# Key projection of a tile's first rows moved from the block stage into the attention's last slots, and weight conversions moved among slots

## The diff under test

The key projection of tile 0 (four times three matmuls) is taken out of the block's list. It is issued by TensorE in the attention's slots 64 to 67, three matmuls at the end of each slot's list, into the first score bank, which is the same bank of PSUM as the block's first one. In the token stage the pieces 2 to 5 of the block's weights are each converted a slot later, or, seen by slots, the piece of slot 10 is done in slot 14 and the order kept.

```diff
-    BLOCK = (8, 9, 10, 11, 12, 13)
+    BLOCK = (8, 9, 11, 12, 13, 14)
...
+            def keys_ahead(t):
+                w = bass.ts(t, P)
+                if t == 0:
+                    pe.wait_ge(s_masked, U - 1)
+                    pe.wait_ge(blk.lo, blk.PIECES)
+                    pe.wait_ge(ahead.x_lo, 1)
+                mm = product(pe, S_bank[0][:], (ahead.XT_h[:, w], ahead.XT_l[:, w]), (blk.chunk(blk.W_h, blk.KEYS)[:, t], blk.chunk(blk.W_l, blk.KEYS)[:, t]), t == 0, t == DT - 1)
+                if t == DT - 1:
+                    mm.then_inc(ahead.k_done, 1)
...
                 for g in range(GROUPS):
                     if (j := tile_at(s, OUT + g)) is not None:
                         out(j, g)
+                if 0 <= s - U < DT:
+                    keys_ahead(s - U)
...
+        ahead_banks = {("kv", 0, 0): unsent.first_banks[0]}
...
                 if what == "kv":
                     wait_for_turned(pe, OF_TILE(n))
-                    projection(bank(what, n, 0), OF_TILE(n), blk.KEYS).then_inc(k_done, 1)
+                    if n:
+                        projection(bank(what, n, 0), OF_TILE(n), blk.KEYS).then_inc(k_done, 1)
                     projection(bank(what, n, 1), OF_TILE(n), blk.VALUES).then_inc(v_done, 1)
...
         def bank_of(what, n, c):
-            return banks[uses.index((what, n, c)) % BANKS]
+            return ahead_banks.get((what, n, c), banks[uses.index((what, n, c)) % BANKS])
```

More of the change, by code:

```diff
@@ L927, in vector, with __init__ @@
             slots(slot, project, lead)
-    return Engines(sync, gpsimd, tensor, scalar, vector), Unsent(O_bank, spread, (O_h, O_l), (Wo_h, Wo_l), Y_bank)
+    return Engines(sync, gpsimd, tensor, scalar, vector), Unsent(O_bank, spread, (O_h, O_l), (Wo_h, Wo_l), Y_bank, S_bank)
 class Unsent:
-    def __init__(self, O_bank, spread, O, Wo, Y_bank):
-        self.O_bank, self.spread, self.O, self.Wo, self.Y_bank = O_bank, spread, O, Wo, Y_bank
+    def __init__(self, O_bank, spread, O, Wo, Y_bank, first_banks):
+        self.O_bank, self.spread, self.O, self.Wo, self.Y_bank, self.first_banks = O_bank, spread, O, Wo, Y_bank, first_banks
 class Moments:
@@ L1026, in __init__ @@
         self.x_done, self.x_hi, self.x_lo = m.sem("x_done"), m.sem("x_hi"), m.sem("x_lo")
+        self.k_done, self.v_done = m.sem("k_done"), m.sem("v_done")
     def load(self, sp):
@@ L1136, in block_project @@
         x_done, x_hi, x_lo = m.sem("x_done"), m.sem("x_hi"), m.sem("x_lo")
-        k_done, v_done, v_hi, v_lo = m.sem("k_done"), m.sem("v_done"), m.sem("v_hi"), m.sem("v_lo")
+        k_done, v_done, v_hi, v_lo = ahead.k_done, ahead.v_done, m.sem("v_hi"), m.sem("v_lo")
         k_sum, k_log, k_root, k_inv, k_left = m.sem("k_sum"), m.sem("k_log"), m.sem("k_root"), m.sem("k_inv"), m.sem("k_left")
```

## The program it belongs to

```python
h = tok(x, Wq, Wk)                      # one-hot + positions, 4 layers of causal attention on itself
h = h + attn(layernorm(h), ...)         # 16 heads of 32, 2 key/value heads, rotary
h = h + ffn(layernorm(h), ...)          # the block: below

def ffn(x):
    res = x
    h = rmsnorm(x, ln1_w)
    q = h @ wq                          # 512 x 2048
    k = h @ wk                          # 512 x 512
    v = h @ wv                          # 512 x 512
    q, k = rmsnorm(q, qnorm_w), rmsnorm(k, knorm_w)
    ...                                 # rotary, 16 heads of 128 on 4 key/value heads, softmax, wo
    ...                                 # router, top 2 of 8 experts
    return x1 + moe
```

## Where the time went without the edit

| what | value |
|---|---|
| median of 3 runs | 397.1 us (396.34 to 397.33) |
| the profiled execution | 397.75 us; span of its slowest core 396.0 us |
| spans of the eight cores | 392.1 to 396.0 us |
| granted TensorE clock, by core | 0.991 to 1.000 |
| busy: TensorE (PE) | 370.0 us, 93% |
| busy: VectorE (DVE) | 251.5 us, 64% |
| busy: ScalarE (ACT) | 236.5 us, 60% |
| busy: GpSimd (POOL) | 188.3 us, 48% |

### One profiled run, no edit

The page is one execution under the profiler, slowest core; times in us unless marked ns, Lnnn a source line. Parts: engine busy times, 40 slices in busy tenths (PEclk is TensorE's granted clock), DMA queues, the critical chain, the costliest instruction groups (busy, mean ns, idle before and its releaser), DMA issues. The chain is left out here.

```text
span 396.0 us, 7525 instructions; the slowest of 8 cores (392.1 to 396.0 us)
## 1 busy us (share of the span) xinstructions
PE 370.0 (93%) x2540; PEld 317.7 (80%) x2540; DVE 251.5 (64%) x665; ACT 236.5 (60%) x579; POOL 188.3 (48%) x151
## 2 busy tenths in 40 slices
PE   8799989999799999998999987899999999999996
PEld 7688978888577787876778766798888888999995
DVE  4655646576737678976865688899887434353234
ACT  3767788632858687974343344898786516554410
POOL 2276999600377667501001242554332623988840
PEclk9999999999969999999999999999999999999999
DMA  6995000000820040001200003990003245955001
GB/s 174 256 325 170 0 2 0 2 0 2 247 74 1 2 94 0 5 0 41 105 2 0 3 0 95 281 238 7 2 0 113 64 145 150 321 170 161 0 2 53
DMA packets 24806, 32.72 MB, mean 83 GB/s; under 512 B 4672, under 2 KB 15040, under 8 KB 24640
## 3 DMA queue, kind: packets, MB, share of 16 engines
q1 hardware_dynamic: 24624, 31.98, 27.2%
q10 hardware_dynamic: 144, 0.26, 0.2%
HBM read 31.71 MB, written 0.52 MB: 81 GB/s over the span
## 5 line engine op out<-in xcount | busy, mean ns | idle before, releaser
L1603 POOL TENSOR_SCALAR ba_Pr<-ba_Pr,ba_rden 128x256 f32<-128x256 f32 (+1 forms) x32 | 26.9, 843 | 39.3 <-DVE ba_rden L1786 39.3
L894 DVE CUSTOM_DVE_ANT_0 at_Pr<-at_S_bank,all_mask 128x128 f32<-128x128 f32 (+3 forms) x64 | 30.1, 488 | 21.2 <-PE at_S_bank L733 20.9
L843 ACT ACTIVATE at_Pr<-at_Pr,at_least 128x128 f32<-128x128 f32 (+3 forms) x64 | 35.9, 562 | 3.0 <-DVE at_least L894 2.7
L227 POOL TENSOR_TENSOR tok_E_l<-all_H,tok_E_h 128x512 fp32r<-128x512 f32 x16 | 20.7, 1296 | 22.9 <-DVE all_H L434 12.3
L739 PE MATMUL at_T_bank<-all_ident,at_Pr 128*128 128x128 f32 x160 | 28.5, 279 | 0.9 <-DVE at_PT L900 0.4
L1083 POOL TENSOR_TENSOR bw_W_l<-bw_W_in,bw_W_h 128x1024 fp32r<-128x1024 f32 x12 | 28.8, 2398 | 0.5
L1899 POOL TENSOR_TENSOR bw_W_l<-bw_W_in,bw_W_h 128x2048 fp32r<-128x2048 f32 x4 | 18.4, 4611 | 20.1 <-ACT bw_W_h L1889 20.1
L1713 ACT ACTIVATE ba_Pr<-ba_Pr,ba_least 128x256 f32<-128x256 f32 (+1 forms) x32 | 19.7, 616 | 13.0 <-DVE ba_least L1773 12.7
L733 PE MATMUL at_S_bank<-at_K_s,at_Q_s 128*128 128x128 f32 (+3 forms) x64 | 24.0, 385 | 2.2 <-DVE at_least L894 2.0
L739 PEld LDWEIGHTS at_T_bank<-all_ident,at_Pr 128*128 128x128 f32 x160 | 20.0, 141 | 4.4 <-issue 1.4
L2133 DVE TENSOR_TENSOR ex_hidden<-ex_U_bank,ex_gate 128x512 f32<-128x512 f32 (+1 forms) x8 | 5.0, 625 | 27.3 <-PE ex_U_bank L102 27.2
(11 more groups left out here) (359 smaller groups left out, 1381.7 us busy)
## 6 DMA issues: line engine op xcount, KB each, us to landing
bw_W_in<-in_blk_w SPq DMA_DIRECT2D x6, 1024.0 KB, 10.7
bw_W_in<-in_blk_wo SPq DMA_DIRECT2D x8, 512.0 KB, 9.8
ew_W_in<-in_wg SPq DMA_DIRECT2D x4, 512.0 KB, 6.4
ew_W_in<-in_wu SPq DMA_DIRECT2D x4, 512.0 KB, 7.6
ew_Wd_in<-in_wd SPq DMA_DIRECT2D x4, 512.0 KB, 9.0
bw_W_in<-in_wg SPq DMA_DIRECT2D x4, 512.0 KB, 4.9
bw_W_in<-in_wu SPq DMA_DIRECT2D x4, 512.0 KB, 6.0
bw_W_in<-in_wd SPq DMA_DIRECT2D x4, 512.0 KB, 6.9
```

The lines of the kernel that those rows point to most:

```text
L227: pool.tensor_tensor(E_l[level % 2][:, j], H[:, j], E_h[level % 2][:, j].bitcast(F32), ALU.subtract).then_inc(enc_lo, 1)
L843: act.activation(Pr[s % NP][:, 0:n], Pr[s % NP][:, 0:n], ACT.Exp, bias=least[:, one], scale=-1.0, accum_out=den[:, j % 2, h:h + 1])\
L894: dve.tensor_tensor_reduce(out=Pr[s % NP][:, 0:n], in0=S_bank[s % 2][:, 0:n], in1=mask[:, SEQ - n:SEQ], scale=-SCALE, scalar=-MASKED, op0= ...
L1603: pool.tensor_scalar(Pr[w % NP][:, 0:n], Pr[w % NP][:, 0:n], rden[:, one], 1.0, ALU.mult, ALU.mult).then_inc(p_norm, 1)
```

## Forecast, written ahead of the run

TensorE was taken to set the pace, except where another engine's queue holds it up. 397.1 - 1.0 + 2.0 = 398.1 us, less a tenth for small waits: 398.0 us, between 396.3 and 399.3 us in 8 cases of 10.

## On the chip

The edit cost 0.72% of the run time.

The kernel with the change takes 399.96 us (median of 6 runs, 399.31 to 400.96) where the kernel before took 397.22 us beside it: ratio 1.0072, 95% interval 1.0056 to 1.0088. It is 2.7 us slower. Measured a second time it took 399.99 us, ratio 1.0071 (1.0055 to 1.0086).

What follows compares the result with a forecast made beforehand.

Steps and rivals of the forecast that it cites:

- The crowded token slot: Token stage: ScalarE's 1.04 us weight piece delays the row copy TensorE awaits; moving it saves about 1.0 us.
- The end of the attention: Sixteen-head attention's last turns: twelve added matmuls cost 2.8 us, 0.8 us fills idle time, so 2.0 us later.
- The start of the block: Block stage: VectorE's unchanged list sets the next projection, which starts as long after the barrier as before.
- The failed step: Block start: TensorE, with 2.8 us less to do, waits instead of working; nearly nothing comes back.
- The strongest way to the other side: Block start: VectorE's list holds less wait, projection 2.8 us nearer the barrier, 395.3 us; faster by over 0.3%: 0.17.

## Afterwards

### Why the prediction was wrong

The prediction was 398.0 us in a range up to 399.3 us; the kernel took 399.96 us. The main cause of the outcome: moving the first key projection into the attention's end lengthened that end by 2.4 us, and the work that it left undone in the block became a wait of 3.1 us, behind which TensorE's clock fell to half; together they outweigh 0.9 us that the other part of the change gains.

- The crowded token slot. Said: ScalarE's 1.04 us piece holds TensorE's row turn, moving it away saves 1.0 us. Right: with the pieces alone moved the mean span of the cores fell by 0.9 us and the time from 397.24 to 396.36 us.
- The end of the attention. Said: twelve matmuls take 2.8 us, 0.8 us of it falls into idle time, so 2.0 us are added. The mechanism holds, the size was off: from one of the attention's last two applies (probabilities by values) to the other the trace shows 5.32 us where there were 2.91, so 2.4 us, and with eleven of the twelve left out those 2.4 us were gone. I took two idle bits as free room (0.20 us and 0.60 us) that stand in the rows of the weight loads, which overlap the matmuls. In the matmul rows TensorE was idle for 0.40 us there, and this was filled: twelve matmuls, at 24 in 5.70 us, are 2.85 us, and 2.85 - 0.40 = 2.45 us.
- The start of the block. Said: VectorE goes through its list at the same pace from the barrier on, so the next projection starts no nearer to it. Right: it starts 9.8 us after the block's start on all eight cores before and on seven of eight after (9.6 us on the eighth).
- The failed step is the one behind it: "TensorE waits instead of working: nearly nothing comes back". The wait was priced at zero. But TensorE's wait went from 0.30 to 3.09 us, and from around its end the granted clock was 0.50 (1.2 GHz) for some microseconds, on every core. From there to the block's first score matmul took 51.0 to 52.5 us instead of 49.6, which is 1.9 us more in the mean of the cores. With 27 transposes that nobody reads in the gap, the clock stayed at 1.00, that way took 49.6 us on every core, and the kernel took 398.56 us beside 399.99 us: 1.4 us by the median, 1.5 us in the mean of the cores.
- The Trainium skill's page "TensorE: Matmul & The Clock Gate" says in its section "Why this matters for your kernels" that idle gaps between bursts of matmuls are to be avoided, since TensorE falls back to the half clock. The traces agree: the gap, 2.9 us on one core and 3.1 us on the others, brought the granted clock down on 31 of the 32 cores in the four profiles that have it (the change twice, the keys moved alone, most of the keys left out).
- The sum of the terms, in mean spans of the eight cores: 393.8 - 0.9 + 2.4 + 1.4 = 396.7 us, which is what was measured (396.67 and 396.70 us). The 1.4 us is what filling the gap gave back, 1.3 us in the first pair and 1.5 us in the second. It is a net figure: by stages, in the mean of the eight cores of the two profiles, the way to the token stage's last row turn is 1.0 us shorter, from there to the block's start 1.7 us longer (2.4 us on cores without a fall of the clock in it), to the first score matmul 1.9 us longer, and the rest 0.3 us longer. Falls of the clock elsewhere, told below, make up the difference, and no run separates them. In its old place the projection was work done while VectorE caught up: it cost no time there and left TensorE a wait of 0.30 us, behind which the clock stayed at 1.00.
- The strongest way to the other side was that the projection would start 2.8 us nearer to the block's start. Nothing of it showed: the projection started no nearer. The true rival was on the slow side, and had no price in the text.

What stays open: the later drop between 236 and 252 us. It was on none of the eight cores of the profile before, on two in each profile of the change and with the keys alone moved, on one with most of the keys left out, on three with the pieces alone moved and on four in each profile with the gap filled, and makes the block's first score matmuls some 1.0 to 1.2 us longer on a core. The clock also falls on some cores early in the attention (100 to 130 us): on six of eight before, on two in each profile of the change, on four with most of the keys left out, and on three in each of the others. Which cores it hits decides which core is the slowest, so the mean of the cores carries the sum better than the median time does. Two long waits of TensorE between 236 and 252 us, of 1.3 and 1.0 us, are the same in the profiles before, of the change, with the pieces alone moved and with the gap filled. Whether the number of cores is chance, or goes with when they arrive, wasn't tried. Nor is it shown why eleven key matmuls less made the gap cheaper: that kernel's mean span was only 0.6 us above the one with the pieces alone moved. The kernel with the gap filled took 398.56 and 399.05 us, where the other terms give 397.2 - 0.9 + 2.4 = 398.7 us.

### What to carry to other kernels

Work that fills a wait of TensorE can be free where it stands, as it was here: before moving it, ask what TensorE does in the hole that it leaves, and price the hole by the clock behind it, not by the wait alone. Room for more matmuls is to be read from idle time in the matmul rows and not from that of the weight loads, which overlap them: here it was 0.40 us and not 0.80. And a change in two parts is to be priced and run in its parts: here, in the mean of the cores, one part alone gained 0.9 us and the other alone lost 3.9 us.

### What the runs showed of the hardware that was not expected

- The same gap doesn't always have the same price. With the change, six cores took 1.4 to 1.6 us longer to the block's first score matmul and the other two 2.9 us, and on one core of the kernel with eleven of the twelve key matmuls left out, with a wait of 3.08 us, the clock never fell and nothing was lost. In the four profiles with the gap, the clock fell 0.6 to 1.0 us before the wait was over on the eight cores that lost 2.7 us or more; on the 23 that lost 1.4 to 1.7 us it fell at most 0.4 us before its end, or up to 1.5 us behind it.
- Transposes of the identity, 27 in 3.1 us, kept TensorE at full clock on all 16 cores profiled. The Trainium skill's page "TensorE: Matmul & The Clock Gate", Part 4 (PE-mode transpose), says that the full clock doesn't engage for transposes; here it was held by them, and the measurement decides for this case.
- The weight loads stand idle for 0.20 us behind a stretch of 32 matmuls of 32 columns, whether the next one waits for an engine (0.20 <-ACT at_Pr) or for nothing (0.20 <-issue), while the matmul rows show no break: a named releaser alone doesn't make an idle bit a wait of TensorE.
